# A kernel of eight stages: chunk attention rewritten as one block, the ternary stage as one block, stage inputs fetched a stage ahead

## The edit

The ternary stage becomes one block. The quantization runs in its first use only, and its result stays in SBUF. The bias is added by GpSimd. Its three inputs are fetched during the first block of the delta stage; the inputs of the chunk stage and of the sparse stage share one arena of SBUF and are fetched in the ternary stage ahead of each. The start of the kernel no longer waits for its two loads before the delta stage begins.

The chunk stage becomes one block with a software pipeline of 24 slots: every engine works on several tiles in one slot. Layer norm is done for all 16 tiles at the start, the projections of queries and keys are done for four tiles at once, and scores and context are products of 32 by 32 pieces. The keys are masked to 4 heads and not to 16, and the values are masked before the product with the probabilities. The probabilities are turned on TensorE and not on VectorE, and GpSimd scales the probabilities, spreads the keys and adds the chunk's result to X. The attention over the means keeps its steps, with eight heads per half of the partitions.

```diff
                 def _(dve):
                     link = counted(dve, S["dve_step"])
+                    dve.wait_ge(C["all_loaded"], 32)
...
 def ternary_layer(nc, W, C, X, tag):
...
+    first = not C["quantized"]
+    C["quantized"] = True
...
-                sp.dma_start(w[:], W["L0_ffn_weight"]).then_inc(S["loaded"], 16)
-                sp.dma_start(alpha[:], W["L0_ffn_alpha"].partition_broadcast(P)).then_inc(S["loaded"], 16)
-                sp.dma_start(bias[:], W["L0_ffn_bias"].partition_broadcast(P)).then_inc(S["loaded"], 16)
+                load_inputs(sp, C, "ternary")
+                load_inputs(sp, C, C["next"])
                 load_local_weights(sp, C)
...
-                pe.wait_ge(S["rowsum_ready"], 1)
-                pe.matmul(ps[:, 0, 0, 0:1], ones, rowsum[:], start=True, stop=True).then_inc(S["total_ps"], 1)
-                pe.wait_ge(S["w_ready"], 1)
-                pe.transpose(ps[:, 1, 0, :], wpos[:], ident).then_inc(S["wT_ps"], 1)
-        clear_signals(nc, S)
-
-        with nc.Block() as block:
-
-            @block.tensor
-            def _(pe):
-                for g in range(TILES // GROUP):
+                if first:
+                    pe.wait_ge(S["rowsum_ready"], 1)
+                    pe.matmul(ps[:, 7, 0, 0:1], ones, rowsum[:], start=True, stop=True).then_inc(S["total_ps"], 1)
+                    pe.wait_ge(S["w_ready"], 1)
+                    pe.transpose(ps[:, 6, 0, :], wpos[:], ident).then_inc(S["wT_ps"], 1)
+
+                def turn_rows(g):
                     pe.wait_ge(S["xn_ready"], g + 1)
                     for i in range(GROUP):
                         mm = pe.transpose(ps[:, g, i, :], xn[:, g * GROUP + i, :], ident)
                     mm.then_inc(S["xnT_ps"], 1)
-                for g in range(TILES // GROUP):
+
+                def rows_out(g):
                     pe.wait_ge(S["xnT_ready"], g + 1)
+                    if first:
+                        pe.wait_ge(S["wT_ready"], 1)
...
+                for g in range(GROUPS + 1):
+                    if g < GROUPS:
+                        turn_rows(g)
+                    if g:
+                        rows_out(g - 1)
...
+                if first:
+                    act.wait_ge(S["wT_ps"], 1)
+                    act.activation(wT, ps[:, 6, 0, :], ACT.Copy).then_inc(S["wT_ready"], 1)
+                for g in range(GROUPS):
                     act.wait_ge(S["xnT_ps"], g + 1)
                     act.activation(xnT[:, g * GROUP:g * GROUP + GROUP, :], ps[:, g], ACT.Copy)\
...
+            @block.gpsimd
+            def _(pool):
+                pool.wait_ge(E["tern_loaded"], 48)
+                for g in range(GROUPS):
+                    pool.wait_ge(S["xn_ready"], g + 1)
+                    own = X[:, g * GROUP:g * GROUP + GROUP, :]
+                    pool.tensor_tensor(own, own, over_middle(bias, GROUP), ALU.add).then_inc(S["bias_added"], 1)
...
-                normalize_tiles(dve, link, X, xn, B, TILES, S["xn_ready"], GROUP)
-                dve.wait_ge(S["xn_ready"], TILES // GROUP)
-                link(dve.tensor_tensor(X[:], X[:], over_middle(bias[:], TILES), ALU.add))
-                for g in range(TILES // GROUP):
+                if first:
+                    dve.wait_ge(E["tern_loaded"], 48)
+                    link(dve.scalar_tensor_tensor(out=wabs[:], in0=w, scalar=-1.0, in1=w, op0=ALU.mult, op1=ALU.max))
+                    dve.tensor_reduce(rowsum[:], wabs[:], X_AXIS, ALU.add).then_inc(S["rowsum_ready"], 1)
+                for t in range(TILES):
+                    ins = dve.bn_stats(B["stats"][:, t, :], X[:, t, :])
+                link(ins)
...
+                link(inverse_root(dve, link, B["var"][:], B["rstd"][:], B["tmp"][:, 0, :], B["tmp"][:, 1, :]))
+                if first:
...
+                    dve.tensor_scalar(wpos[:], wpos[:], alpha, None, ALU.mult).then_inc(S["w_ready"], 1)
+                for t in range(TILES):
+                    ins = dve.tensor_scalar(xn[:, t, :], X[:, t, :], B["mv"][:, t, 0:1], B["rstd"][:, t:t + 1],
+                                            ALU.subtract, ALU.mult)
+                    if t % GROUP == GROUP - 1:
+                        ins.then_inc(S["xn_ready"], 1)
+                for g in range(GROUPS):
                     dve.wait_ge(S["y_ps"], g + 1)
+                    dve.wait_ge(S["bias_added"], g + 1)
...
+                def turn_rows(g):
+                    pe.wait_ge(S["xl_ready"], g + 1)
+                    if g >= 2:
...
+                def project_q(g):
+                    pe.wait_ge(S["xT_ready"], g + 1)
+                    pe.matmul(ps[:, GROUP_BANKS[g % 2], :], wl[:, 0, :], xlT[:, g % 2, :], start=True, stop=True)\
+                        .then_inc(S["q_ps"], 1)
...
+                def project_values(t):
+                    g, i = t // GROUP, t % GROUP
+                    pe.wait_ge(S["xT_ready"], g + 1)
+                    if t:
+                        pe.wait_ge(S["vblk_ready"], t)
+                    for j in range(QUADS):
+                        first = P * i + CH * j
+                        for c in range(4):
+                            mm = pe.matmul(ps[CH * c:CH * c + CH, VALUE_BANK, DIM * j:DIM * j + DIM],
+                                           xlT[:, g % 2, first:first + CH], wl[:, 2, :], start=True, stop=True)
+                    mm.then_inc(S["v_ps"], 1)
+
+                def scores(t):
+                    g, i = t // GROUP, t % GROUP
+                    pe.wait_ge(S["q_ready"], g + 1)
+                    pe.wait_ge(S["kexp_ready"], t + 1)
+                    if t >= 2:
+                        pe.wait_ge(S["shifted"], t - 1)
+                    for quarter in range(4):
+                        for j in range(QUADS):
+                            first = P * i + CH * j
+                            mm = pe.matmul(ps[CH * j:CH * j + CH, SCORE_BANKS[t % 2], P * quarter:P * quarter + P],
+                                           qexp[:, g % 2, quarter, first:first + CH],
+                                           kexp[:, t % 2, j].rearrange("p h k -> p (h k)"), start=True, stop=True)
+                    mm.then_inc(S["scores_ps"], 1)
+
+                def turn_probs(t):
+                    pe.wait_ge(S["probs_ready"], t + 1)
+                    if t:
+                        pe.wait_ge(S["turned"], t)
+                    for c in range(4):
+                        mm = pe.transpose(ps[:, TURN_BANK, P * c:P * c + P],
+                                          e[:, t % 2, 4 * c:4 * c + 4, :].rearrange("p h k -> p (h k)"), ident)
+                    mm.then_inc(S["turned_ps"], 1)
+
+                def context(t):
+                    pe.wait_ge(S["turned"], t + 1)
+                    pe.wait_ge(S["vblk_ready"], t + 1)
+                    if t >= 2:
+                        pe.wait_ge(S["chunk_ready"], t - 1)
+                    for j in range(QUADS):
+                        own = slice(CH * j, CH * j + CH)
+                        for c in range(4):
+                            quarter = slice(CH * c, CH * c + CH)
+                            mm = pe.matmul(ps[quarter, CONTEXT_BANKS[t % 2], own], vblk[:, t % 4, j, quarter],
+                                           eT[:, t % 2, c, own], start=True, stop=True)
+                    mm.then_inc(S["ctx_ps"], 1)
...
+                def rows_out(t):
+                    pe.wait_ge(S["ctx_ready"], t + 1)
+                    pe.matmul(ps[:, CONTEXT_BANKS[t % 2], 256:256 + DIM], ctxT[:, t % 2, :], wl[:, 3, :],
+                              start=True, stop=True).then_inc(S["y_ps"], 1)
...
+                for n in SLOTS:
+                    if valid(n - 2):
+                        context(n - 2)
+                    if group_at(n + 6) is not None:
+                        turn_rows(group_at(n + 6))
+                    if group_at(n + 5) is not None:
+                        project_q(group_at(n + 5))
+                    if group_at(n + 4) is not None:
+                        project_k(group_at(n + 4))
+                    if valid(n - 2):
+                        rows_out(n - 2)
+                    if valid(n - 1):
+                        turn_probs(n - 1)
+                    if valid(n + 2):
+                        project_values(n + 2)
+                    if valid(n + 1):
+                        scores(n + 1)
+
...
+                for n in SLOTS:
+                    if valid(n - 2):
+                        keep_context(n - 2)
+                    if valid(n):
+                        exponentials(n)
+                    if group_at(n + 6) is not None:
+                        keep_rows(group_at(n + 6))
+                    if group_at(n + 5) is not None:
+                        spread_queries(group_at(n + 5))
+                    if group_at(n + 4) is not None:
+                        keep_keys(group_at(n + 4))
+                    if valid(n - 1):
+                        keep_probs(n - 1)
+
...
```

(190 more changed lines are left out.)

385 lines of the change are left out of this document (162 added, 223 removed).

## What the kernel has to compute

```python
ORDER = ["delta", "ternary", "chunks", "ternary", "sparse", "local", "global", "local"]

def ternary_quantize(w):
    delta = THRESH_FACTOR * jnp.mean(jnp.abs(w))
    return jnp.where(w > delta, 1.0, jnp.where(w < -delta, -1.0, 0.0)).astype(w.dtype)

# of the chunk stage, used with D = 128, num_heads = 16: within a chunk of 32 rows, and over the chunk means
def _mha_residual(x, Wq, Wk, Wv, Wo, num_heads):
    *lead, S, D = x.shape
    hd = D // num_heads
    scale = 1.0 / jnp.sqrt(jnp.asarray(hd, x.dtype))
    q = (x @ Wq).reshape(*lead, S, num_heads, hd)
    k = (x @ Wk).reshape(*lead, S, num_heads, hd)
    v = (x @ Wv).reshape(*lead, S, num_heads, hd)
    scores = jnp.einsum('...qhe,...khe->...hqk', q, k) * scale
    attn = jax.nn.softmax(scores, axis=-1)
    ctx = jnp.einsum('...hqk,...khe->...qhe', attn, v)
    ctx = ctx.reshape(*lead, S, D)
    return x + ctx @ Wo
```

## The kernel as it stood

| | us |
|---|---|
| median of 3 runs | 4176.59 |
| lowest and highest | 4173.04, 4177.93 |
| the profiled execution, its time | 4173.57 |
| its span | 4171.8 |

### One profiled run, no edit

The page is one execution under the profiler, slowest core; times in us unless marked ns, Lnnn a source line. Parts: engine busy times, 40 slices in busy tenths (PEclk is TensorE's granted clock), DMA queues, the critical chain, the costliest instruction groups (busy, mean ns, idle before and its releaser), DMA issues. The chain is left out here.

```text
span 4171.8 us, 59847 instructions
## 1 busy us (share of the span) xinstructions
PE 3505.7 (84%) x22189; PEld 2135.3 (51%) x22189; DVE 2748.3 (66%) x5121; ACT 1813.8 (43%) x3243; POOL 1525.3 (37%) x981
## 2 busy tenths in 40 slices
PE   6999999999634532379984999999999999988997
PEld 4787877877511221257772333333333333335776
DVE  4556565565458755577775677677767776757776
ACT  2343444443200001079981333333333333337997
POOL 1211212111000000056650655565565556656664
PEclk9999999999755555689996999999999999999999
DMA  2000000000010000000001000000000000010000
GB/s 86 1 1 1 1 1 1 1 1 1 5 43 0 0 6 0 8 34 2 2 2 35 1 1 1 1 1 1 1 1 1 1 1 1 1 41 1 2 2 12
DMA packets 22047, 31.16 MB, mean 7 GB/s; under 512 B 8866, under 2 KB 18508, under 8 KB 20300
## 3 DMA queue, kind: packets, MB, share of 16 engines
q1 hardware_dynamic: 21772, 27.46, 2.2%
HBM read 26.40 MB, written 1.05 MB: 7 GB/s over the span
## 5 line engine op out<-in xcount | busy, mean ns | idle before, releaser
L2763 POOL TENSOR_TENSOR global_acc_pool<-global_acc_pool,global_probs 128x1024 f32<-128x1024 f32 x320 | 776.3, 2426 | 470.8 <-ACT global_probs L2716 454.0
L2716 ACT ACTIVATE global_probs<-global_ps 128x1024 f32<-128x1024 f32 x512 | 524.7, 1025 | 884.0 <-PE global_ps L2589 823.0
L2811 DVE TENSOR_REDUCE global_part<-global_ps 128x2 f32<-128x1024 f32 x512 | 624.5, 1220 | 430.6 <-PE global_ps L2571 430.5
L2589 PE MATMUL global_ps<-global_q,global_k 64*128 64x512 f32 x2048 | 523.0, 589 | 0.0
L2600 PE MATMUL global_ps<-global_probs,global_v 128*64 128x512 f32 x2048 | 495.7, 605 | 0.0
L2571 PE MATMUL global_ps<-global_khh,global_qhh 64*128 64x512 f32 x1024 | 325.1, 632 | 35.7 <-DVE global_part L2811 33.7
L992 DVE COPY_PREDICATED delta_Y<-delta_tri,delta_ps 128x512 f32<-128x512 uint32 x192 | 140.2, 730 | 290.9 <-PE delta_ps L531 290.9
L2587 PE MATMUL global_ps<-global_mrow,global_first 64*128 64x512 f32 x1024 | 323.9, 629 | 0.0
L898 POOL TENSOR_TENSOR delta_gm<-C_tile,delta_g 128x1024 f32<-128x1024 f32 x16 | 30.3, 1896 | 715.8 <-PE delta_ps L451 685.7
L2600 PEld LDWEIGHTS global_ps<-global_probs,global_v 128*64 128x64 f32 x2048 | 124.3, 136 | 282.5 <-issue 161.4
L2571 PEld LDWEIGHTS global_ps<-global_khh,global_qhh 64*128 64x128 f32 x1024 | 98.0, 188 | 322.9 <-DVE global_part L2811 259.2
(11 more groups left out here) (595 smaller groups left out, 7094.8 us busy)
## 6 DMA issues: line engine op xcount, KB each, us to landing
delta_cw<-in_conv_taps SPq DMA_DIRECT2D x4, 1024.0 KB, 11.1
local_tab<-in_rot_tables SPq DMA_DIRECT2D x2, 2048.0 KB, 12.0
local_tab<-in_rot_tables SPq DMA_DIRECT2D x2, 1536.0 KB, 7.6
localw_wqkv<-in_L_ffn_wqkv SPq DMA_DIRECT2D x2, 768.0 KB
delta_wqkvz<-in_L_attn_a_W_qkvz SPq DMA_DIRECT2D x1, 1024.0 KB, 5.8
local_tab<-in_rot_tables SPq DMA_DIRECT2D x2, 512.0 KB, 4.1
global_cos<-in_rope_cos SPq DMA_DIRECT2D x2, 512.0 KB, 10.4
global_sin<-in_rope_sin SPq DMA_DIRECT2D x2, 512.0 KB, 11.9
```

The source lines that it names most:

```text
L2589: mm = pe.matmul(ps[:, 2 * (at % 2) + s, :], k2[own, group_of(u) % 2, P * k:P * k + P], q[own, u % 3, :], start=False, stop=True)
L2716: act.activation(probs[:, at % RING, :], ps[:, 2 * (at % 2):2 * (at % 2) + 2, :].rearrange("p b n -> p (b n)"), ACT.Exp).then_inc(S["probs ...
L2763: ins = eng.tensor_tensor(sums[:, u % 2, :], sums[:, u % 2, :], probs[:, at % RING, :], ALU.add)
L2811: dve.tensor_reduce(part[:, u % 2, r % SLOTS, :], ps[:, 5:7, :], X_AXIS, ALU.max)\
```

## On the chip

Faster: a run takes 6.3% less time than it did.

The kernel takes 3912.52 us (median of 4 runs, 3909.9 to 3917.07) against 4176.68 us before. The ratio is 0.937, with a 95% interval of 0.9354 to 0.9386. The span of the profiled execution is 3908.4 us, where it was 4171.8: 263.4 us less. The mean granted clock of TensorE rose from 0.908 to 0.943.

A forecast was written before the change was run, and what follows sets the result against it. VectorE was taken to bound the kernel where the change acts, TensorE taking turns. Savings of 158 us in the chunk stage, 25 before it, 17 after it and 3 at the start sum to 203, giving 3974 us, range 3930 to 4020.

The forecast's parts named there:

- VectorE bounds the chunk stage before, with TensorE taking turns: Old chunk stage: in 70 us VectorE is busy 54 us, TensorE 35 us at half clock, GpSimd not at all.
- In the new stage TensorE sets the pace: New chunk stage: VectorE's passes over 2048 numbers a partition go, GpSimd takes a share, so TensorE sets the pace.
- A slot takes 8 us, 16 slots 128: New chunk stage: 96 small matmuls at 65 ns take 6.3 us, other work 1.5; sixteen slots of 8 us are 128.
- At half clock a set takes 1.94 us, so a slot is near 8 us too: New chunk stage: at half clock 16 matmuls of 128 columns take 1.94 us, leaving the slot near 8 us.
- Norms and filling 22, draining 6, the means 28: New chunk stage outside the sixteen slots: norms and filling 22 us, draining 6, the means 28.
- 25 us are saved between delta and chunks, since the issue of the local weights ends near 1161: Between delta and chunks, 52.2 us before: weight issue runs to 1161.4 us, chunks begin near 1165, 25 us saved.
- 17 us between chunks and sparse, 20 us left: Between chunks and sparse: 36.9 us shrink to about 20 as loads and quantization go, 17 us saved.
- The start gives 3 us: Start of the kernel: the change there saves 3 us.

## Review

### Why the prediction was wrong

The prediction, 3974 us with a range from 3930 to 4020, had the direction right and the list of parts right. One size was wrong, and so was the account of what sets the pace in the new chunk stage. The kernel took 3912.5 us.

The main cause of the measured gain is the rewritten chunk stage, 342.0 us before and 119.2 after. With the old ternary stage and old fetching put back and the chunk stage new, the kernel took 3945.6 us, so the new chunk stage brings 229 of 264 us. Two things make up the stage's gain of 223 us. With the same new steps done one tile after the other, the stage took 260.1 us and the kernel 4056.1: the overlap of tiles is worth 141 us and the lighter steps, with shorter norms and means, 82. Some of the 141 is the clock: one tile after the other leaves TensorE idle half of the time, and it was granted 0.55 to 0.63 of full speed, against 1.00 in the overlapped stage. By an estimate from the longer TensorE rows of a tile that is 37 us; no run tried it alone.

Step by step:

- "VectorE bounds the chunk stage before, with TensorE taking turns" was right by the trace of the kernel before. In the round of 18.60 us between two shifts, at 1219.39 and 1237.99, VectorE stood idle 3.2 us, 2.6 of them for TensorE's projections, and 8.2 us went to its three passes over 2048 numbers a partition, of which this is the first:

```profile
1229.97 2.29 DVE L1381 TENSOR_TENSOR chunks_kexp<-chunks_ps,chunks_hm 128x2048 f32<-128x2048 f32 x1 [2.58 <-PE chunks_ps L1343]
```

- "In the new stage TensorE sets the pace" missed. A slot is a loop of TensorE and VectorE through the one bank that holds the values: TensorE can't write the next values before VectorE has emptied the bank, and VectorE does that behind the shift, which waits for scores, which TensorE issues behind the values. Issuing the scores ahead of the values, with the same work, cut the plain slot from 4.18 to 3.50 us and the stage from 119.2 to 111.1.
- "A slot takes 8 us, 16 slots 128" is the step that failed. The 16 slots took 65.9 us, and these 62 us are, with small differences that nearly cancel, the whole miss of 61.5. Of a slot's 8 us, 6.3 were the three sets of small matmuls, 96 instructions at 65 ns. In the kernel after the three sets took 2.24 us (1207.26 to 1209.50 us). The 65 ns were misread. They are the busy time of one group of the local stage's small matmuls, 33.5 us, over its 512 instructions. But the same loop issues 512 more of another group in between, so the same microseconds are counted for both. The view of the lines for the other group, the window of both together (length, busy time of TensorE and of its weight loads), and their timeline, all of the kernel before:

```profile
L2037 PE MATMUL local_ps<-local_pT,local_v 128*64 128x64 f32 x512 | 31.8, 223 | 0.0
```

```profile
0.00:2600.00 2600.00, 37.20 (x1024) 32.78 (x1024) 0.86 0.03 9
```

```profile
2002.01 0.29 PE L2037 MATMUL local_ps<-local_pT,local_v 128*64 128x64 f32 x4
2002.12 0.29 PE L2037 MATMUL local_ps<-local_pT,local_vmix 128*64 128x64 f32 x4
2002.24 0.29 PE L2037 MATMUL local_ps<-local_pT,local_v 128*64 128x64 f32 x4
```

  Together they are 37.2 us for 1024 instructions, 36 ns each. At 36 ns the three sets would have been 3.5 us and the 16 slots 45 us less, an estimate that accounts for most of the miss; 3 us more are the rounding of 7.8 to 8.
- The rest of that term, about 14 us, is that the new matmuls are cheaper than that row, less what the loop through the value bank adds to TensorE's own sum of work. The row's matmuls write two halves of the output partitions in turn, and those of a slot four groups of 32, at 26 ns an instruction; the context's have 32 columns in place of 128. The groups matter: with four matmuls in a row put on the same group, an instruction for values took 70 ns in the mean, the three sets about 4.6 us, the slot 6.50 us, the stage 152.4 and the kernel 3942.7, 30 us more. Even so the three sets stayed below the 6.3 us that were predicted.
- "At half clock a set takes 1.94 us, so a slot is near 8 us too" had the row right and the state wrong. Where the clock did stay near half, with tiles one after the other, the set for values took 1.94 us. But the overlapped stage keeps TensorE busy 13.3 us of 16 and had the full clock. The two roads to 8 us did not support each other: one had a price per instruction that was too high, the other a clock that was too low.
- "Norms and filling 22, draining 6, the means 28" held: 21.3, 4.7 and 27.3 us.
- "25 us are saved between delta and chunks, since the issue of the local weights ends near 1161" held: 27.2 us, and the chunk stage begins 1.2 us after the last of these loads is issued. Of this, 10.8 us belong to the new chunk stage itself, which works on norms while its inputs land: with the old ternary stage and old fetching the stretch was 41.4 us where it had been 52.2.
- "17 us between chunks and sparse, 20 us left" was a little high: 13.9 saved, 23.0 left. The normalization of 16 tiles took 7.07 us instead of 4.19, for the reason told below.
- "The start gives 3 us" is open: the profiled executions show 1.2 us, but executions of the same code up to the end of delta lie up to 5.5 us apart.

The matmuls side by side are also told by the Trainium skill, in "TensorE: Matmul & The Clock Gate", Part 3 on packing small matmuls: products whose outputs lie in different groups of 32 partitions run concurrently, 2.38 times as fast for three of them at 512 columns. The runs here agree for four groups at 128 columns: 26 ns an instruction, against 70 with four in a row on the same group.

### What to carry to other kernels

Before dividing a line's busy time by its count, look whether another line runs in the same stretch: take both together, or the step from start to start. Here 65 ns were 36. Price a small matmul from a row that has the same pattern of neighbours: if they write different groups of 32 output partitions, a set costs a fraction of what it costs on one group. The order of a loop nest is enough to lose it. Before taking an engine's sum of work as the length of a pipelined slot, follow the loop through every single-buffered bank: here the order of two issues was worth 0.7 us of 4.2. When a stage becomes dense, price it at the clock that a dense stage has in the same trace, and not at that of the sparse stage it replaces.

### What the runs showed of the hardware

VectorE's normalizing pass slows down when GpSimd adds the bias at the same time. From the view of that line in the kernel after (ns, minimum, median and maximum), then the first ternary stage in the timelines of VectorE and of GpSimd:

```profile
L1287 DVE TENSOR_SCALAR ternary_xn<-X,ternary_gmv,ternary_grstd x32: 332/338/1325, 1149.8 to 1296.6; 128x128 f32<-128x128 f32 x32
```

```profile
1149.79 7.07 DVE L1287 TENSOR_SCALAR ternary_xn<-X,ternary_gmv,ternary_grstd 128x128 f32<-128x128 f32 x16
```

```profile
1151.05 1.26 POOL L1261 TENSOR_TENSOR X<-X,inputs_tern_bias 128x512 f32<-128x512 f32 x1 [88.67 <-DVE ternary_xn L1287]
1152.99 1.30 POOL L1261 TENSOR_TENSOR X<-X,inputs_tern_bias 128x512 f32<-128x512 f32 x1 [0.67 <-DVE ternary_xn L1287]
```

One tile's pass takes 338 ns. Three of the 16 took 1285 to 1324 ns, each one that started beside a GpSimd addition of about 1.3 us: 7.07 us for 16 tiles against 4.19 before. So moving the addition off VectorE saved its 2.29 us there and cost 2.9 us in the passes. This was seen in the trace and not tried by itself. The Trainium skill, "SBUF — State Buffer", section "Who interferes with whom", says that the two engines share a pair of ports, held by one instruction to its end, and that this kind of VectorE operation can take it; the trace agrees: the longest pass started 0.02 us behind the first addition and ended 0.08 us after it.

Weights 32 wide are no cheaper by themselves than weights 128 wide. With four matmuls in a row put on the same group of 32 output partitions, the last instructions of a set for values, 128 columns each, started 0.10 to 0.11 us apart. The four of a tile's turning, with weights 128 wide, took 0.60 us in the kernel after, the last of them 0.27: 0.11 us a step too, both at a clock of 1.00. What made the small matmuls cheap is that four of them run in one such step.

Busy time over count gives more than the step where few instructions run in a row, since each run ends with the full length of its last one. In the delta stage of the kernel before, weights 128 wide, the view of the lines gives (busy us and mean ns of one, after the count):

```profile
L516 PE MATMUL delta_ps<-delta_T,delta_NT 128*128 128x128 f32 x1536 | 195.1, 278 | 0.7 <-ACT delta_T L809 0.7
```

That is 127 ns each, 195.1 us over 1536. The single records of that line start 111 or 112 ns apart in 1327 of 1535 cases, at a clock of 0.98.
